# A mixture-of-experts block: routing's tables move into other buffers, and half of the second-layer weights are fetched in the attention

## The chip, the cores and the metric

The kernel runs as one program on one core of a Trainium2 chip. The time is that of one execution on the device, in microseconds (us). Three runs of the kernel before were timed: 463.49, 463.14 and 460.66 us, a median of 463.14 us. One further execution was profiled.

The engines have short names in the rows: PE is TensorE, the matrix engine (PEld its weight loads), DVE is VectorE, ACT is ScalarE, POOL is GpSimd and SP is SyncE, which here only issues transfers. A line number such as L1023 is a line of the kernel before.

## The reference

The input x has 16 sequences of 128 tokens of width 512, 2048 tokens in all; ctx has 16 x 128 rows of width 128. All is float32. Two residual steps follow one another:

- x = x + tanh(g_xattn) * (attention(layernorm(x), ctx, ctx) @ Wc.T + bc), with 16 query heads of width 32 that share 4 key and value groups.
- x = x + tanh(g_ffn) * ffn(layernorm(x)).

The ffn is a mixture of experts with a shared part:

```python
routing = softmax(x @ gate_w.T)                  # 16 experts
topw, sel = top_k(routing, 2); topw /= sum(topw) # each token goes to two experts
hmid = silu(x @ w1[e].T) * (x @ w3[e].T)         # per chosen expert, 128 wide
moe_out = sum over the two of topw * (hmid @ w2[e].T)
shared = sigmoid(x @ shared_gate_w.T) * ((silu(x @ ws_gate.T) * (x @ ws_up.T)) @ ws_down.T)
ffn = moe_out + shared
```

The weights of the first layer (w1 and w3 together) are 8 MB, those of the second layer (w2) 4 MB; here 1 MB is 1024 x 1024 bytes.

## The kernel before, in words

Each engine has its own instruction list, written out by hand in program order; engines wait for one another on semaphores only. Nothing is planned at run time. The work falls into five stages.

**Attention.** A software pipeline of 23 steps over the 16 sequences. In step i, SP issues the loads of the keys of sequence i and of x of sequence i + 2 and stores the normalised rows of sequence i - 5 to HBM; TensorE makes the scores of sequence i - 2, the transposes of i - 3, and the products of i - 4. The loads of the keys wait until the scores two sequences back are made (`load_keys`, L250). The weights of the shared part, 1 MB each, are issued by SP in steps 6 (two) and 8 (one).

**Routing.** After the last step, VectorE picks the two best experts of each token (L972 to L989), counts tokens by expert, and gives each token a place: the routed tokens are laid out in 40 tiles of 128 slots (NT = 40), each tile having two halves of 64 slots with an expert each. `place_k` (L1020, L1021) picks each token's place and tile out of tables by expert. Then two tables of ones and zeros are made, as bf16: `slot_hot` (L1023, one instruction over 32 x 128 elements a partition) and `tile_hot` (L1025, L1028, L1031, over 32 x 40 elements). TensorE multiplies the two (L562), 32 products into one bank; that gives the token of each slot. VectorE turns the result into indices (L1046 to L1048, `slot_token`), which releases both GpSimd's gathers and TensorE's next products.

**The shared part of the first 512 tokens** lies between and after these on TensorE: `shared_gate` (L491), `shared_up` (L498), `shared_down` (L507). It fills TensorE's time while VectorE routes.

**Routed tiles.** GpSimd gathers the 128 rows of a tile from HBM by index (L382) into a ring of three buffers, `gathered`; the gather of tile t waits until the rows of tile t - 3 are turned. TensorE turns the rows (`turn_tokens`, four transposes, L403), ScalarE copies them to SBUF (L761), TensorE multiplies by the expert's first-layer weights (`first_layer`, L599 and L602 for the two halves), ScalarE and VectorE apply silu and the product, and TensorE multiplies by the second-layer weights (`second_layer`, L613 and L615). Tiles go in pairs. The weights of a tile's second half are copied first to fixed places: by VectorE into `w13_second` (L1108), by ScalarE into `w2_second` (L766).

**The rest of the shared part**, tokens 512 to 2047, in split float32 parts (L637), with the routed results gathered back and added; then the stores.

The buffer `experts` (96 KB of each of the 128 partitions, 16 experts with 1536 floats each) holds the first-layer weights in its lower two thirds and the second-layer weights in its upper third. Before the weights are loaded, both parts serve as working space: the lower one for the attention, the upper one for routing's tables. For that reason SP issues the first-layer load (L300) when the attention is over, and the second-layer load (L303), all 4 MB in one transfer, only when VectorE has finished routing (`experts_done`, L1056). Before the first routed tile, TensorE waits for both loads (L572, L573), and ScalarE for the second (L751).

Of the kernel before, what the change touches and what calls it, by code (L numbers as in the profile page):

```python
# [53 lines left out]
def flamingo_block(nc, x, ctx, keys_t, g_xattn, g_ffn, wc_t, bc, gate_t, sgate_t, w13_t, w2_t, wsg_t, wsu_t, wsd_t,  # L54
# [8 lines left out]
    with ExitStack() as stack:  # L63
        def sb(name, shape, dt=F32):
            return stack.enter_context(nc.sbuf_tensor(name, shape, dt))
# [16 lines left out]
        shared = sb("shared", [P, 4 * D])  # L82
        gathered = sb("gathered", [P, RING, D])
# [9 lines left out]
        part_expert = sb("part_expert", [P, NT * PARTS], I32)  # L93
        w2_second = sb("w2_second", [P, 2, D])
# [25 lines left out]
        bias_out = own(D)  # L120
        neg_max = own(H)
# [9 lines left out]
        logitsT = own(B * P)  # L131
# [6 lines left out]
        tri_e = own(E * E)  # L138
        picked = own(TOPK * B * E).rearrange("p (k n) -> p k n", k=TOPK)
        picked_any = own(B * E // 2, BF16)  # L140
        count_e, tiles_e, start_e, end_e = own(E), own(E), own(E), own(E)
        tiles_int = own(E, I32)
        before = own(E * E)
        full_tiles = own(B * E)
        full_int = own(B * E, I32)
        place = own(B * E)
# [5 lines left out]

        slot_hot = logitsT.bitcast(BF16).rearrange("p (n s) -> p n s", n=TOPK * B)
        tile_hot_f32 = own(max(2 * D, TOPK * B * NT))
        tile_hot = tile_hot_f32[:, 0:TOPK * B * NT].bitcast(BF16).rearrange("p (n w t) -> p n w t", n=TOPK * B, w=2)
        xn = tile_hot_f32[:, 0:2 * D].rearrange("p (u n) -> p u n", u=2)
        token_f = own(NT)
        iota_s = own(NT * PARTS)
        passed = own(NT * PARTS * E)
        place_k = passed[:, 0:TOPK * B * E].rearrange("p (k n) -> p k n", k=TOPK)  # L160
        expert_f = own(NT * PARTS)
        gap = own(2 * B)
        assert used[0] <= E * (DC * 2 * I + D)
# [30 lines left out]
        w2_loaded = sem("w2_loaded")  # L194
        consts = sem("consts")
# [49 lines left out]
        def _(sp):  # L245
# [30 lines left out]
            for i in range(2, B + 5):  # L276
                if i < B:
                    load_keys(i)
                if i + 2 < B:
                    load_x(i + 2)  # L280
                if has(i, 5):
                    store_xn2(i - 5)
                if i in (3, 5, 7):
                    load_values((i - 1) // 2)
                if i == 4:
                    with nc.allow_non_contiguous_dma(reason="the gates"):
                        sp.wait_ge(gates_zeroed, 1)
                        sp.dma_start(gates[:, :, 0:E], gate_t.rearrange("(c p) e -> p c e", p=P)).then_inc(gates_loaded, 16)
                        sp.dma_start(gates[:, :, E:E + 1], sgate_t.rearrange("(c p) e -> p c e", p=P)).then_inc(gates_loaded, 16)
                if i == 6:  # L290
                    sp.dma_start(ws_gate[:, :, :], wsg_t.rearrange("(c p) n -> p c n", p=P)).then_inc(shared_loaded, 16)
                    sp.dma_start(ws_up[:, :, :], wsu_t.rearrange("(c p) n -> p c n", p=P)).then_inc(shared_loaded, 16)
                if i == 8:
                    sp.wait_ge(wc_lows, HG)
                    sp.dma_start(ws_down[:, :, :], wsd_t.rearrange("(c p) n -> p c n", p=P)).then_inc(shared_loaded, 16)
# [7 lines left out]
            sp.dma_start(experts[:, E * DC * 2 * I:], w2_t).then_inc(w2_loaded, 16)  # L303
# [96 lines left out]
        def _(pe):  # L400
# [160 lines left out]
            for n in range(TOPK * B):  # L561
                mm = pe.matmul(bank[2][:, 0:2 * NT], slot_hot[:, n, :], tile_hot[:, n, :, :].rearrange("p w t -> p (w t)"),  # L562
                               start=(n == 0), stop=(n == TOPK * B - 1))
# [9 lines left out]
            pe.wait_ge(w2_loaded, 16)  # L573

# [113 lines left out]
        def _(act):  # L688
# [62 lines left out]
            act.wait_ge(w2_loaded, 16)  # L751

# [64 lines left out]
        def _(dve):  # L817
# [201 lines left out]
            for table, result in ((place, slot_f), (full_tiles, tile_f)):  # L1019
                then(nc.vector.tensor_tensor(place_k, picked, table.unsqueeze(1).to_broadcast([P, TOPK, B * E]), ALU.mult))  # L1020
                then(nc.vector.tensor_reduce(result, place_k.rearrange("p k (b e) -> p k b e", b=B), AX.X, ALU.add))  # L1021
            hidden_shared(0, 1)
            nc.vector.tensor_tensor(slot_hot, slot_f.rearrange("p k b -> p (k b)").unsqueeze(2).to_broadcast([P, TOPK * B, P]),  # L1023
                                    iota_p.unsqueeze(1).to_broadcast([P, TOPK * B, P]), ALU.is_equal)
            then(nc.vector.tensor_tensor(tile_hot[:, :, 0, :], tile_f.rearrange("p k b -> p (k b)").unsqueeze(2).to_broadcast([P, TOPK * B, NT]),  # L1025
                                         iota_t.unsqueeze(1).to_broadcast([P, TOPK * B, NT]), ALU.is_equal))
            for k in range(TOPK):
                last = nc.vector.tensor_tensor(tile_hot[:, k * B:(k + 1) * B, 1, :], tile_hot[:, k * B:(k + 1) * B, 0, :],  # L1028
                                               iota_e[:, 0:B].unsqueeze(2).to_broadcast([P, B, NT]), ALU.mult)
            then(last)  # L1030
            nc.vector.tensor_scalar(tile_hot[:, :, 0, :], tile_hot[:, :, 0, :], own_p[:, 0:1], None,  # L1031
                                    ALU.mult).then_inc(hots_done, 1)
# [173 lines left out]
```

## Time and profile before

| | before |
|---|---|
| median of three runs | 463.14 us |
| lowest and highest | 460.66 and 463.49 us |
| the profiled execution | 463.18 us |
| its span on the core | 461.2 us |
| busy: PE, DVE, ACT, POOL | 415.0, 299.9, 224.0, 183.8 us |
| granted TensorE clock, mean | 0.989 |

The span runs from the first to the last instruction; 2.0 us of the profiled execution lie outside it. Busy times add up what an engine executed and say nothing about who waits for whom; for that the trace is asked for the chain of work that ended last, for the waits, and for stretches of time.

### The profile page before, as it was taken

How to read it: one execution, taken by the hardware profiler on the slowest of the kernel's cores; microseconds unless marked ns; L12 is line 12 of the kernel's file. 1: busy time of each engine (PE TensorE's matmuls, PEld its weight loads, DVE VectorE, ACT ScalarE, POOL GpSimd, SP SyncE). 2: the span in 40 equal slices, each digit the busy share in tenths (PEclk: the TensorE clock that was granted, in tenths of full speed). 3: DMA queues.
4: the chain of work that ended last, by engine and by line, in shares of the span. 5: the costliest groups of instructions: out<-in, count | busy, mean ns of one | idle time of the engine just before them, and what ended most of it. 6: DMA issues, size and time to landing. Idle time of an engine off the chain costs nothing.

```text
span 461.2 us, 9194 instructions
## 1 busy us (share of the span) xinstructions
PE 415.0 (90%) x2853; PEld 274.6 (60%) x2853; DVE 299.9 (65%) x681; ACT 224.0 (49%) x774; POOL 183.8 (40%) x200
## 2 busy tenths in 40 slices
PE   1587888888988896999699999999999999999997
PEld 1454666666656643444455565556555588888885
DVE  5668989899988736990346455655555887856513
ACT  2669998998899814100144434443444623112211
POOL 3747776777677600010332233223300277720000
PEclk9999999999999999899799999999999999999999
DMA  6423485332220107829334554455442377830202
GB/s 183 146 60 80 147 259 167 111 92 71 85 76 24 48 23 297 382 95 390 113 97 140 176 184 145 144 171 182 146 126 95 106 234 238 285 121 1 91 0 91
DMA packets 27550, 64.84 MB, mean 141 GB/s; under 512 B 5105, under 2 KB 7153, under 8 KB 27249
## 3 DMA queue, kind: packets, MB, share of 16 engines
q1 hardware_dynamic: 21744, 45.40, 28.3%
q0 software_dynamic: 5760, 18.88, 13.8%
q8 instruction: 24, 0.39, 0.3%
q14 instruction: 22, 0.17, 0.1%
HBM read 45.39 MB, written 18.87 MB: 139 GB/s over the span
## 4 chain that ended last, share of the span: by engine, by line
PE 67%; ACT 18%; DVE 6%; issue 4%; DMA 2%; SPq 1%; POOL 1%; ACTq 0%; DVEq 0%
PE bank L637 20%; PE bank L599 15%; ACT experts L696 14%; PE bank L403 8%; PE bank L613 7%; PE bank L456 4%; PE bank L507 3%; PE bank L491 2%; ACT experts L711 2%; PE bank L439 2%; DMA ws_down<-wc_t 2%; PE bank L498 2%; ACT xnT L705 1%; PE bank L470 1%; PE bank L588 1%
## 5 line engine op out<-in xcount | busy, mean ns | idle before, releaser
L696 ACT ACTIVATE experts<-bank,experts 128x128 f32<-128x128 f32 x256 | 90.5, 423 | 8.5 <-DVE experts L852 8.5
L382 POOL DMA_INDIRECT gathered<-xn_dram,slot_token x40 | 38.3, 957 | 128.0 <-PE bank L403 89.7
L346 POOL TENSOR_TENSOR experts<-experts 128x512 f32<-128x512 f32 x64 | 69.5, 1098 | 18.6 <-DVE experts L859 17.5
L599 PE MATMUL bank<-experts,shared 128*64 x320 | 74.5, 387 | 0.0
L602 PE MATMUL bank<-xnT,shared 128*64 128x256 f32 x320 | 74.5, 387 | 0.0
L696 ACT ACTIVATION_READ_ACCUMULATOR experts<-bank,experts 128x1 f32 x256 | 67.7, 265 | 0.0
L637 PE MATMUL bank<-x_parts,ws_parts 128*128 128x512 f32 x264 | 61.7, 391 | 0.0
L403 PE MATMUL bank<-ident,experts 128*128 128x128 f32 x320 | 49.0, 286 | 12.4 <-POOL experts L346 7.3
L599 PEld LDWEIGHTS bank<-experts,shared 128*64 128x64 f32 x320 | 42.7, 139 | 24.4 <-issue 4.3
L637 PEld LDWEIGHTS bank<-x_parts,ws_parts 128*128 128x128 f32 x264 | 49.6, 188 | 10.7 <-issue 0.5
L403 PEld LDWEIGHTS bank<-ident,experts 128*128 128x128 f32 x320 | 37.7, 145 | 23.3 <-POOL experts L346 9.7
L394 POOL DMA_INDIRECT experts<-y_dram,slot_row x32 | 33.2, 1037 | 35.7 <-DMA y_dram<-shared 26.2
L711 ACT ACTIVATE experts<-bank 128x512 f32<-128x512 f32 x64 | 36.8, 651 | 18.3 <-PE bank L403 18.3
L756 ACT ACTIVATE silu_c<-bank 128x128 f32<-128x128 f32 x40 | 11.1, 277 | 69.2 <-PE bank L602 69.2
L852 DVE TENSOR_REDUCE experts<-bank 128x4 f32<-128x512 f32 x64 | 42.2, 680 | 2.7 <-PE bank L456 2.7
L602 PEld LDWEIGHTS bank<-xnT,shared 128*64 128x64 f32 x320 | 42.8, 139 | 0.0
L1095 DVE TENSOR_TENSOR hid<-bank,silu_c 128x128 f32<-128x128 f32 x40 | 11.7, 291 | 46.5 <-ACT silu_c L756 46.4
L1108 DVE COPY xnT<-experts 128x1024 f32 x40 | 27.7, 694 | 18.1 <-issue 18.1
L613 PE MATMUL bank<-experts,hidT 128*64 x80 | 37.6, 593 | 0.0
L615 PE MATMUL bank<-w_second,hidT 128*64 128x512 f32 x80 | 37.6, 593 | 0.0
L439 PE MATMUL bank<-wc_high,oT_parts 128*128 128x512 f32 x64 | 27.8, 435 | 10.6 <-DVE oT_parts L865 10.6
L332 POOL TENSOR_TENSOR experts<-experts,minus_half 128x1 f32<-128x1 f32 x32 | 20.6, 643 | 36.0 <-DVE experts L894 22.0
(137 smaller groups left out, 729.3 us busy)
## 6 DMA issues: line engine op xcount, KB each, us to landing
y_dram<-shared SPq DMA_DIRECT2D x40, 256.0 KB, 2.3
xs<-x SPq DMA_DIRECT2D x16, 256.0 KB, 3.0
experts<-keys_t SPq DMA_DIRECT2D x64, 64.0 KB, 2.0
xn_dram<-experts SPq DMA_DIRECT2D x16, 256.0 KB, 3.1
experts<-w_t SPq DMA_DIRECT2D x1, 4096.0 KB, 14.9
out<-xs SPq DMA_DIRECT2D x16, 256.0 KB, 2.9
ws_down<-wc_t SPq DMA_DIRECT2D x1, 1024.0 KB, 7.7
experts<-ctx SPq DMA_DIRECT2D x4, 256.0 KB, 4.2
```

Source lines behind the costliest of these rows:

```text
L346: pool.tensor_tensor(p4, p4, s4, ALU.mult).then_inc(normed[j], 1)
L382: pool.indirect_dma_start(gathered[:, t % RING, :], None, xn_dram, bass.IndirectOffsetOnAxis(ap=slot_token[:, t:t + 1].bitcast(U32), axis= ...
L403: last = pe.transpose(dst[:, c * P:(c + 1) * P], src[:, c * P:(c + 1) * P], ident[:, :])
L439: pe.matmul(wc_bank[:, :], oT_parts[:, u, 0, j * P:(j + 1) * P], w[:, j, :], start=(j == 0 and w is wc_high), stop=False)
L599: pe.matmul(bank[4 + u][0:PW, 0:2 * I], xgT[:, u, c * P:at], w13[:, bass.ds(expert[t] * DC + c, 1), :], start=(c == 0), stop=(c == DC - 1) ...
L602: mm = pe.matmul(bank[4 + u][PW:P, 0:2 * I], xgT[:, u, at:(c + 1) * P], w13_second[u][:, c, :], start=(c == 0), stop=(c == DC - 1), tile_p ...
L613: pe.matmul(bank[2 + u][0:PW, :], hidT[:, u, 0:PW], w2[:, bass.ds(expert[t], 1), :], start=True, stop=True, tile_position=(0, 0))
L615: pe.matmul(bank[2 + u][PW:P, :], hidT[:, u, PW:P], w2_second[:, u, :], start=True, stop=True, tile_position=(0, PW)).then_inc(y_done, 1)
L637: mm = pe.matmul(into, left(l), right(r), start=(first and (l, r) == (0, 0)), stop=(last and r == 1))
L696: last = nc.scalar.activation(probs[:, h * P:(h + 1) * P], bank[j][:, g * P:(g + 1) * P], ACT.Exp, bias=neg_max[:, h:h + 1], accum_out=row ...
L711: nc.scalar.activation(probsT[:, j, :], turn[TURN_OF[j]][:, :], ACT.Copy).then_inc(pT_saved[j], 1)
L852: nc.vector.tensor_reduce(neg_max[:, j * NG:(j + 1) * NG], bank[j][:, :].rearrange("p (g t) -> p g t", g=NG), AX.X, ALU.max, negate=True). ...
```

## The change

The space in `experts` is laid out anew so that the upper half of the second-layer weights' place (experts 8 to 15) is free from the start:

- `slot_hot` is made in two tables of 16 x 128 elements, one in `gathered`, one in `w2_second` (which lies in front of `silu_c`, `hid` and `hidT`); `tile_hot` in two tables of 16 x 2 x 40, one in the place of `silu_c`, `hid` and `hidT`, one where the saved logits were; `place_k` lies in `w2_second`; `passed` lies over tables that are no longer read; `xn`, the attention's first normalised rows, moves to the lower part; `logitsT` is cut to the 512 columns that are used.
- VectorE makes `slot_hot`, the first half of `tile_hot` and its last scaling in two instructions each instead of one. The two multiplications of L1028 were two already.
- SP issues experts 8 to 15 of the second-layer weights, 2 MB, as four transfers of 512 KB in steps 9 to 12 of the attention, each behind that step's loads and store. The transfer at L303 keeps experts 0 to 7, 2 MB.
- TensorE (behind L573) and ScalarE (behind L751) wait for a second semaphore, `w2_early`.

The order of the instructions on every engine is otherwise unchanged. The core of the diff:

```diff
+        gathered_at = nc.sbuf_base
         gathered = sb("gathered", [P, RING, D])
...
+        second_at = nc.sbuf_base
         w2_second = sb("w2_second", [P, 2, D])
...
+        xn = own(2 * D).rearrange("p (u n) -> p u n", u=2)
...
-        logitsT = own(B * P)
+        tile_hot_1 = own(TOPK * B * NT // 2)
+        logitsT = tile_hot_1[:, 0:B // QUAD * P]
...
-        assert used[0] <= E * (DC * 2 * I + D)
+        assert used[0] <= E * DC * 2 * I + E // 2 * D
+
+        slot_hot = [nc.alloc_sbuf_tensor_at(f"slot_hot{k}", [P, B, P], BF16, offset=at)
+                    for k, at in enumerate((gathered_at, second_at))]
+        tile_hot = [nc.alloc_sbuf_tensor_at("tile_hot0", [P, B, 2, NT], BF16, offset=second_at + 2 * D * 4),
+                    tile_hot_1.bitcast(BF16).rearrange("p (n w t) -> p n w t", n=B, w=2)]
+        place_k = nc.alloc_sbuf_tensor_at("place_k", [P, TOPK, B * E], F32, offset=second_at)
...
+                if 9 <= i < 9 + QUAD:
+                    at, n = E // 2 * D + (i - 9) * (E // 2 // QUAD) * D, E // 2 // QUAD * D
+                    sp.dma_start(experts[:, E * DC * 2 * I + at:E * DC * 2 * I + at + n],
+                                 w2_t[:, at:at + n]).then_inc(w2_early, 16)
...
-            sp.dma_start(experts[:, E * DC * 2 * I:], w2_t).then_inc(w2_loaded, 16)
+            sp.dma_start(experts[:, E * DC * 2 * I:E * DC * 2 * I + E // 2 * D], w2_t[:, 0:E // 2 * D]).then_inc(w2_loaded, 16)
...
             pe.wait_ge(w2_loaded, 16)
+            pe.wait_ge(w2_early, 16 * QUAD)
...
             act.wait_ge(w2_loaded, 16)
+            act.wait_ge(w2_early, 16 * QUAD)
...
-            nc.vector.tensor_tensor(slot_hot, slot_f.rearrange("p k b -> p (k b)").unsqueeze(2).to_broadcast([P, TOPK * B, P]),
-                                    iota_p.unsqueeze(1).to_broadcast([P, TOPK * B, P]), ALU.is_equal)
-            then(nc.vector.tensor_tensor(tile_hot[:, :, 0, :], tile_f.rearrange("p k b -> p (k b)").unsqueeze(2).to_broadcast([P, TOPK * B, NT]),
-                                         iota_t.unsqueeze(1).to_broadcast([P, TOPK * B, NT]), ALU.is_equal))
             for k in range(TOPK):
-                last = nc.vector.tensor_tensor(tile_hot[:, k * B:(k + 1) * B, 1, :], tile_hot[:, k * B:(k + 1) * B, 0, :],
+                nc.vector.tensor_tensor(slot_hot[k][:, :, :], slot_f[:, k, :].unsqueeze(2).to_broadcast([P, B, P]),
+                                        iota_p.unsqueeze(1).to_broadcast([P, B, P]), ALU.is_equal)
+                last = nc.vector.tensor_tensor(tile_hot[k][:, :, 0, :], tile_f[:, k, :].unsqueeze(2).to_broadcast([P, B, NT]),
+                                               iota_t.unsqueeze(1).to_broadcast([P, B, NT]), ALU.is_equal)
+            then(last)
+            for k in range(TOPK):
+                last = nc.vector.tensor_tensor(tile_hot[k][:, :, 1, :], tile_hot[k][:, :, 0, :],
                                                iota_e[:, 0:B].unsqueeze(2).to_broadcast([P, B, NT]), ALU.mult)
             then(last)
-            nc.vector.tensor_scalar(tile_hot[:, :, 0, :], tile_hot[:, :, 0, :], own_p[:, 0:1], None,
-                                    ALU.mult).then_inc(hots_done, 1)
+            for k in range(TOPK):
+                last = nc.vector.tensor_scalar(tile_hot[k][:, :, 0, :], tile_hot[k][:, :, 0, :], own_p[:, 0:1], None, ALU.mult)
+            last.then_inc(hots_done, 1)
```

## Rows read from the trace of the kernel before

**Rows 1.** The page of the profile: the span, and the chain's shares by engine.
```profile
span 461.2 us, 9194 instructions
...
PE 67%; ACT 18%; DVE 6%; issue 4%; DMA 2%; SPq 1%; POOL 1%; ACTq 0%; DVEq 0%
```

**Rows 2.** The chain that ended last, 219 to 230 us: start, length, what ran.
```profile
219.04 2.21 issue
221.25 0.64 PE bank L403 x4
...
222.15 3.36 DMA gathered<-xn_dram,slot_token
...
225.55 1.11 PE bank L403 x4
...
227.29 0.42 PE bank L599
...
229.45 0.21 PE bank L599
```

**Rows 3.** SP's issues in order of time: start, length, line, transfer.
```profile
54.81 0.67 SPq L292 DMA_DIRECT2D ws_up<-wsu_t  x1
...
78.91 2.76 SPq L254 DMA_DIRECT2D experts<-keys_t  x4
...
206.23 0.33 SPq L303 DMA_DIRECT2D experts<-w_t  x1
```

**Rows 4.** DMA issues by line: count, KB each, median us from issue to landing.
```profile
experts<-w_t SPq DMA_DIRECT2D x1, 4096.0 KB, 14.9
...
ws_up<-wsu_t SPq DMA_DIRECT2D x1, 1024.0 KB, 11.1
...
experts<-w_t SPq DMA_DIRECT2D x1, 22.2
```

**Rows 5.** Window: length; busy us of PE, PEld, DVE, ACT, POOL; clock; DMA; GB/s.
```profile
260.00:300.00 40.00, 40.00 (x310) 23.50 (x308) 21.52 (x49) 16.76 (x36) 11.66 (x14) 1.00 0.51 165
```

**Rows 6.** Waits of TensorE, 229 us to the end: total, times, longest.
```profile
PE bank L403 <- ACT shared L761: 0.4, 1, 0.4
```

**Rows 7.** The chain through VectorE's tables, 181 to 200 us.
```profile
181.93 0.77 DVE experts L981 x2
...
185.17 0.18 DVE experts L1005
...
185.59 0.44 DVE experts L1007
...
192.19 4.33 DVE experts L1023
...
197.96 1.57 DVE experts L1028 x2
...
199.56 0.56 DVE experts L1031
```

**Rows 8.** The chain in the attention: three of the score products.
```profile
59.39 1.17 PE bank L456 x32
...
68.48 1.17 PE bank L456 x32
...
95.76 1.17 PE bank L456 x32
```

**Rows 9.** Waits of SP's queue over the whole run.
```profile
SPq L51 <- PE bank L456: 83.5, 14, 9.7
```

**Rows 10.** Busy us by window while the second-layer weights land.
```profile
205.00:220.00 15.00, 14.04 (x33) 6.00 (x32) 2.63 (x9) 0.00 (x0) 3.08 (x3) 1.00 0.82 331
```

**Rows 11.** Gathers of token rows, 205 to 260 us: issue to landing.
```profile
DMA to landing us min/median/max: 3.3/3.7/14.6
```

**Rows 12.** A window about the first-layer products' start: granted clock after POOL.
```profile
222.00:229.00 7.00, 5.43 (x24) 3.60 (x26) 1.01 (x2) 1.19 (x2) 3.90 (x4) 0.51 0.46 125
```

**Rows 13.** A window during routing: granted clock after POOL.
```profile
180.00:190.00 10.00, 7.63 (x29) 3.50 (x29) 8.88 (x44) 2.11 (x3) 0.00 (x0) 0.83 0.97 419
```

More of the change, by code:

```diff
@@ L138, in flamingo_block @@
         tri_e = own(E * E)
+        passed_at = used[0]
         picked = own(TOPK * B * E).rearrange("p (k n) -> p k n", k=TOPK)
+        before = own(E * E)
+        full_int = own(B * E, I32)
+        place = own(B * E)
+        assert used[0] - passed_at == NT * PARTS * E
+        passed = experts[:, passed_at:used[0]]
         picked_any = own(B * E // 2, BF16)
@@ L142, in flamingo_block @@
         tiles_int = own(E, I32)
-        before = own(E * E)
         full_tiles = own(B * E)
-        full_int = own(B * E, I32)
-        place = own(B * E)
         slot_f = own(TOPK * B).rearrange("p (k b) -> p k b", k=TOPK)
@@ L151, in flamingo_block @@
         own_p = own(1)
[L153 to L156, printed above, removed]
         token_f = own(NT)
         iota_s = own(NT * PARTS)
-        passed = own(NT * PARTS * E)
-        place_k = passed[:, 0:TOPK * B * E].rearrange("p (k n) -> p k n", k=TOPK)
         expert_f = own(NT * PARTS)
         gap = own(2 * B)
-        assert used[0] <= E * (DC * 2 * I + D)
+        assert used[0] <= E * DC * 2 * I + E // 2 * D
[4 more added lines that the diff above has]
+        place_k = nc.alloc_sbuf_tensor_at("place_k", [P, TOPK, B * E], F32, offset=second_at)
         hidT_s = shared[:, :].rearrange("p (i n) -> p i n", i=IC)
@@ L194, in flamingo_block @@
         w2_loaded = sem("w2_loaded")
+        w2_early = sem("w2_early")
         consts = sem("consts")
@@ L561, in _ @@
             for n in range(TOPK * B):
-                mm = pe.matmul(bank[2][:, 0:2 * NT], slot_hot[:, n, :], tile_hot[:, n, :, :].rearrange("p w t -> p (w t)"),
+                mm = pe.matmul(bank[2][:, 0:2 * NT], slot_hot[n // B][:, n % B, :],
+                               tile_hot[n // B][:, n % B, :, :].rearrange("p w t -> p (w t)"),
                                start=(n == 0), stop=(n == TOPK * B - 1))
@@ L1019, in _ @@
             for table, result in ((place, slot_f), (full_tiles, tile_f)):
-                then(nc.vector.tensor_tensor(place_k, picked, table.unsqueeze(1).to_broadcast([P, TOPK, B * E]), ALU.mult))
-                then(nc.vector.tensor_reduce(result, place_k.rearrange("p k (b e) -> p k b e", b=B), AX.X, ALU.add))
+                then(nc.vector.tensor_tensor(place_k[:, :, :], picked, table.unsqueeze(1).to_broadcast([P, TOPK, B * E]), ALU.mult))
+                then(nc.vector.tensor_reduce(result, place_k[:, :, :].rearrange("p k (b e) -> p k b e", b=B), AX.X, ALU.add))
```

## The prediction

> **What bounds the kernel now.** I read the page first: its chain of waits puts two thirds of the 461.2 us span on TensorE [rows 1]. So the question is where TensorE stands still, and which of that the change reaches. The change touches the hand-over from routing to the routed tiles; the chain of waits of that stretch shows it [rows 2]. TensorE ends `shared_down` (L507) at 219.04 us and the chain then has 2.21 us in which TensorE waits for no compute engine, until the first transposes of gathered rows at 221.25. What ends that wait is a transfer: SP issues the 4 MB of second-layer weights at 206.23 [rows 3] and they take 14.9 us to land [rows 4], which is 221.13, and TensorE's list has the wait for them just ahead of those transposes. A second wait follows, one that no weights explain: the gather of tile 3 goes into the ring buffer that tile 0's transposes free, is issued at 222.15 and lands 3.36 us later; only then come its transposes, 1.11 us, and the first-layer products at 226.66 [rows 2].
>
> From there on TensorE hardly stops. Between 260 and 300 us it is busy for all 40 us [rows 5], and from 229 us to the end the trace lists one wait of it, of 0.4 us [rows 6]. So a shift at the hand-over reaches the end of the run in full, and nothing later takes it back. The sum is made against the profiled execution: 461.2 us of span and 2.0 us around it, 463.18 us, which is 0.04 above the median of the three runs.
>
> **The wait for the weights.** With 2 MB at L303 instead of 4 MB, the landing comes sooner. Half of 14.9 us gives 213.7 us. The other end: 8 MB took 22.2 us and 4 MB 14.9 [rows 4], a slope of 1.8 us for each MB, so 2 MB would take 11.2 us and land at 217.5. Both ends lie ahead of 219.04; I take about 214, nearer to the first, since the slow 4 MB shared the engines with three gathers (below). So the wait goes, whichever end holds: 2.21 us less the 0.04 us that an ordinary hand-over between engines takes in this chain, **-2.17 us**. The wait for the gather of tile 3 stays, but starts earlier, because GpSimd's issue waits for tile 0's transposes and for nothing else; GpSimd has no work ahead of it.
>
> **VectorE's tables.** Three instructions become six, over the same elements. They lie on the path: TensorE's products at L562 start when the last of them is done, and what follows (tokens, `shared_down`, the gathers, L303 itself) starts later by as much. Two instructions of 256 elements take 0.77 us in the chain where one takes 0.44 [rows 7]; the second adds 0.33, of which 0.27 are its 256 elements at the pace of the 4096-element one (4.33 us, about 1.06 ns each). An added instruction thus costs 0.06 us. Three cost **+0.2 us**. From above, an instruction of 16 elements stands alone at 0.18 us [rows 7], so 0.5 us for three. Should the halves of the last scaling also fall to the pace of the multiplications (1.57 us for two of 640 elements, against 0.56 for the whole scaling of 1280 now [rows 7]), another 1.0 us comes on top: 1.5 us at most. From below, zero: no element is left out. I take 0.2, since back-to-back pairs are what the change makes.
>
> The Trainium skill, page "VectorE: DVE Perf Modes", section "The TRN2 errata — SBUF-src ops pay a fixed extra latency per instruction", speaks against splitting: small pieces each pay a fixed part, measured there at about 150 cycles of 0.96 GHz. By it the three cost 0.47 us, an estimate from that page, and the sum would end 0.27 us higher. The pair of 256 elements [rows 7] says that most of that part is hidden between neighbours.
>
> **The early fetch.** Four issues of some 0.4 us stand on SP's queue behind the loads and the store of steps 9 to 12; SP waits 83.5 us in all for the scores that free the key buffers [rows 9], so its issue time costs nothing. What is queued behind them are the next step's key loads, and these have room: the keys of sequence 9 are issued at 78.91 [rows 3] and first used by the score products at 95.76 [rows 8], 16.9 us later. A 512 KB transfer should land in less than the 11.1 us that 1 MB took right behind another [rows 4]. That one, `ws_up`, was issued at 54.81 [rows 3], so it was in flight, with `ws_gate` ahead of it, when the score products started at 59.39; the next started at 68.48, 9.09 us later, and from there to 95.76 there are three steps of 9.09 each without such a load [rows 8]. The data is there some 100 us before it is read. Zero; if the cover were gone, a step would be late by at most one landing, 11 us.
>
> **The added waits** on TensorE and ScalarE are for a count long reached. TensorE's costs at most the 0.04 us of an ordinary hand-over; ahead of the first tile that is on the path, and I put it at **+0.03**. Behind ScalarE's stands the copy of tile 0's rows, which waits for TensorE anyway. The moved buffers (`xn`, `logitsT`, `place_k`, `passed`) change no instruction's size: zero, since the same accesses go to other addresses of the same partitions; a gain is excluded for the same reason.
>
> The sum: -2.17 + 0.20 + 0.03 = -1.94, so 463.18 - 1.94 = **461.2 us**. This holds if TensorE's clock after the hand-over costs what it costs now.
>
> **The clock.** It does cost something. From 222 to 229 us the granted clock averages 0.51 [rows 12]: after the two waits TensorE ran at 1.2 GHz for nearly all of that. Tile 3's transposes took 1.11 us, tile 0's at full clock 0.64; and from 226.66 to about 228.9 the first-layer products took 0.42 us a pair instead of 0.21 [rows 2], so 1.1 us were lost there. Together 1.6 us on the path. The change removes the first of the two idle stretches and leaves the second, about 1.8 us after three tiles' transposes, so the clock may or may not fall.
>
> **Rivals.**
>
> *The clock stays up.* For it: the fall came right behind the 2.21 us wait, which goes; afterwards transposes follow the products at once. Against it: no dense products run between 219.3 and about 224.3 even then, and during routing the clock also fell, to a mean of 0.83 over 180 to 190 us, where TensorE was busy for 7.63 of 10 us [rows 13]. The time: 461.2 - 1.6 = 459.6 us.
>
> *The clock falls later and longer, and the kernel is slower.* The place is the first-layer products from 224.3 us on, which are dense and on the path, so each microsecond at half clock loses half of one. A low stretch as long as the present one, 6.8 us (0.49 below full, over 7 us, at half clock [rows 12]), wholly on those products loses 3.4 instead of 1.6: 463.0. It turns into a loss where more than 7.1 us of low clock fall there (twice 1.6 + 1.94). With one more stretch like that of routing (0.17 of 10 us, 3.4 us [rows 13]), 10.2 us, it loses 5.1: 463.18 - 1.94 + 3.5 = 464.7 us. For it: two low stretches are there today. Against it: today the clock was up again before the first pair of tiles had run its first-layer products, since those from 229.45 us on took 0.21 us [rows 2].
>
> *The wait is not for the weights alone.* Gathers of this stretch took up to 14.6 us to land against 3.7 in the middle [rows 11], so tiles 0 to 2 might be the late ones, and the wait would remain: 463.18 + 0.2 = 463.4 us. Against it: from 205 to 220 us 331 GB/s moved [rows 10], 5.0 MB in decimal units, of which the weights are 4.2 and three gathers 0.8. The gathers are slow because of the weights; with 2.1 MB less, the remaining 2.9 need some 9 us at that rate and are through by about 215.
>
> **How the numbers follow.** The sum with the clock as now has a chance of 0.55; the clock up, or half of that gain, 0.28; a later low stretch 0.10, of which 0.04 on the slower side; the remaining wait 0.05; something in the attention 0.02. The first case alone reaches from 460.9 (no cost of the tables) to 462.5 (1.5 us for them). The range takes in the clock's best case, 459.6, less another 0.8, half of the present loss, for low stretches elsewhere that may come or not (one of the three runs lies 2.5 us under the median), so 458.8, and reaches above to the later low stretch and the remaining wait, 463.5. A difference of 1% (4.6 us) is about what a measurement of this kernel can tell from none. Under 458.5 the forecast puts only the best of the clock cases, 0.09; above 467.8 only a mishap in the attention's steps, 0.02; the rest, 0.89, lies within 1%.
>
> **What would show it.** Right: the 2 MB transfer lands before `shared_down` ends, and the transposes follow within 0.1 us; the two `slot_hot` instructions and their neighbours together take 0.1 to 0.3 us more; score products stay 9.09 us apart in steps 9 to 13; the first-layer products start at 224 to 225 us instead of 226.66; and from there the two traces run parallel. Wrong: an idle stretch ahead of tile 0's transposes that a gather ends; attention steps over 9.2 us; or a granted clock below 1 across the first pairs for longer than now.

## The result

Twenty runs of each kernel on the same chip gave a median of 458.36 us for the changed kernel (454.62 to 463.08) and 460.98 us for the one before (457.49 to 464.1). The ratio is 0.9939 with a 95% interval of 0.9911 to 0.9967: 2.8 us faster, between 1.5 and 4.1. That ratio compares fast runs only and so leaves out three of the changed kernel's twenty (462.61, 463.01 and 463.08 us), each over 1.5% above its fastest; over all twenty the medians differ by 2.6 us and the means by 2.2, between 0.7 and 3.6. The forecast was 461.2 us within 458.8 to 463.5, and a shift of -1.94. The shift lies in the measured interval; the time lies 0.4 us below the range. The kernel before itself came out 2.2 us lower in these runs than the 463.14 on which the forecast stood; of its twenty runs, the first three among them, only three are longer than that.

The profiled execution of the changed kernel took 460.75 us, 2.43 less than the one before. The page's first line and the chain's shares, to be read beside [rows 1]:

```profile
span 459.0 us, 9203 instructions
...
PE 67%; ACT 18%; DVE 6%; issue 3%; DMA 2%; SPq 1%; POOL 1%; ACTq 0%; DVEq 0%
```

TensorE still holds two thirds of the chain; what shrank is the share of "issue", from 4% to 3%. The chain of the hand-over (start, length, what ran), to be read beside [rows 2]:

```profile
205.69 14.00 PE bank L518 x32
219.69 0.45 PE bank L414 x4
...
220.40 3.16 DMA gathered<-xn_dram,slot_token
...
223.61 1.11 PE bank L414 x4
224.72 0.62 PE bank L612
...
225.35 0.42 PE bank L612
...
226.63 0.21 PE bank L612
```

The 2.21 us of idle time are gone: `shared_down` (L518 here) ends at 219.69 and the transposes follow at once. The wait for tile 3's gather stays, 3.16 us, now from 220.40. The first-layer products (L612) start at 224.72 and take 0.42 us a pair only up to 226.6; before, they started at 226.66 and took 0.42 up to about 228.9. The transfers, to be read beside [rows 4] (KB each, us from issue to landing):

```profile
experts<-w_t SPq DMA_DIRECT2D x4, 512.0 KB, 4.9
experts<-w_t SPq DMA_DIRECT2D x1, 2048.0 KB, 9.0
```

VectorE's tables, in the chain, beside [rows 7]:

```profile
192.59 2.20 DVE slot_hot L1038
194.78 0.74 DVE tile_hot L1040
195.52 2.20 DVE slot_hot L1038
197.72 0.75 DVE experts L1040
...
200.08 0.39 DVE tile_hot L1048
200.47 0.31 DVE experts L1048
...
200.82 1.32 PE bank L573 x32
```

From the start of `slot_hot` to the first product that uses it, it now takes 8.23 us (192.59 to 200.82), before 7.98: +0.25. The two ends in the kernel before:

```profile
192.19 4.33 DVE experts L1023
...
200.17 1.40 PE bank L562 x32
```

To see what belongs to the change and what to the run, I cut each profiled execution at five marks: VectorE's copy of the logits (the attention's end), the first product with `slot_hot`, the end of `shared_down`, the first transposes of hidden rows, and the first shared product behind the routed tiles. Lengths in us; the stretch between the third and the fourth mark is called the hand-over below. "low" is the part of it at 1.2 GHz, worked out from the granted clock over it (twice what is missing to 1, times the length).

| profiled execution | logits at | to `slot_hot` products | `shared_down` end to hidden transposes | low | to shared products | to the end |
|---|---|---|---|---|---|---|
| before | 177.44 | 22.73 | 13.98 | 6.7 | 123.2 | 104.9 |
| changed | 177.83 | 22.99 | 11.15 | 3.3 | 123.3 | 104.9 |
| e1, tables only | 172.70 | 23.00 | 14.05 | 6.7 | 123.3 | 105.0 |
| e2, half load | 173.82 | 23.71 | 11.55 | 3.5 | 123.2 | 104.9 |
| e3, fetched twice | 174.35 | 23.97 | 14.29 | 6.9 | 123.2 | 105.1 |
| e4, change again | 174.15 | 23.01 | 11.47 | 3.4 | 123.2 | 105.2 |
| e5, gap filled | 178.23 | 23.02 | 10.24 | 0 | 123.2 | 104.9 |
| e6, products first | 177.11 | 23.08 | 12.32 | 0 | 125.9 | 105.0 |
| e7, some early products | 177.49 | 23.01 | 10.22 | 0 | 123.2 | 104.9 |
| e9, copies early too | 174.31 | 23.96 | 9.89 | 0 | 124.9 | 104.9 |
| e10, change, warm start | 173.54 | 23.83 | 11.65 | 3.5 | 123.2 | 104.9 |
| e11, tile 3 behind | 179.11 | 23.00 | 7.89 | 0 | 123.2 | 105.0 |
| e12, both | 172.39 | 22.99 | 7.95 | 0 | 123.5 | 104.9 |
| e13, before, warm start | 172.49 | 22.93 | 13.28 | 3.5 | 123.4 | 105.0 |

Between the second and third mark all fourteen have 18.86 or 18.87 us. Three things vary: when the attention ends, by up to 6.7 us, whatever the kernel; the hand-over, which the change is about; and, by up to 1 us, the ranking in front of the tables.

### The profile page after: what moved, and what is told of

It is laid out like the page before. It is cut to its first block, busy times and chain, and to the rows that moved or that the text cites. A ratio compares the mean times of both kernels' runs of the same rounds, so it can differ in the third digit from the quotient of the medians.

```text
span 459.0 us, 9203 instructions
## 1 busy us (share of the span) xinstructions
PE 412.5 (90%) x2853; PEld 273.9 (60%) x2853; DVE 300.1 (65%) x684; ACT 223.9 (49%) x774; POOL 183.8 (40%) x200
## 3 DMA queue, kind: packets, MB, share of 16 engines
HBM read 45.39 MB, written 18.87 MB: 140 GB/s over the span
## 4 chain that ended last, share of the span: by engine, by line
PE 67%; ACT 18%; DVE 6%; issue 3%; DMA 2%; SPq 1%; POOL 1%; ACTq 0%; DVEq 0%
PE bank L650 20%; PE bank L612 15%; ACT experts L709 14%; PE bank L414 8%; PE bank L626 7%; PE bank L467 4%; PE bank L518 3%; PE bank L502 2%; ACT experts L724 2%; PE bank L450 2%; DMA ws_down<-wc_t 2%; PE bank L509 2%; ACT xnT L718 1%; PE bank L481 1%; PE bank L601 1%
## 5 line engine op out<-in xcount | busy, mean ns | idle before, releaser
L612 PE MATMUL bank<-experts,shared 128*64 x320 | 74.2, 386 | 0.0
L612 PEld LDWEIGHTS bank<-experts,shared 128*64 128x64 f32 x320 | 42.6, 138 | 24.3 <-issue 4.3
```

What stands on the lines that cost most here:

```text
L612: pe.matmul(bank[4 + u][0:PW, 0:2 * I], xgT[:, u, c * P:at], w13[:, bass.ds(expert[t] * DC + c, 1), :], start=(c == 0), stop=(c == DC - 1) ...
```

## The experiments

Each run's kernel is the changed one with the edit shown, except e2 and e13, which start from the kernel before. Times are medians beside the kernel before on the same chip.

### e1: the tables without the early fetch

```diff
-                if 9 <= i < 9 + QUAD:
...
-                                 w2_t[:, at:at + n]).then_inc(w2_early, 16)
...
-            sp.dma_start(experts[:, E * DC * 2 * I:E * DC * 2 * I + E // 2 * D], w2_t[:, 0:E // 2 * D]).then_inc(w2_loaded, 16)
+            sp.dma_start(experts[:, E * DC * 2 * I:], w2_t).then_inc(w2_loaded, 16)
```

Both waits on `w2_early` go with it.

> The changed kernel without the early fetch: the tables stay moved and split, but the second-layer weights come again as one transfer of 4 MB behind routing. My theory (the gain is the wait for these weights, the price is three more VectorE instructions): the idle stretch of some 2.2 us ahead of tile 0's transposes is back, the two halves of slot_hot and what follows take 0.2 to 0.3 us longer than before, and the time is 0.2 to 0.3 us above the kernel before. Rival (the new layout itself is what helps, for example by other addresses): faster than before by 1 us or more.

Measured: 461.14 us over 12 runs against 460.1 over 35, ratio 1.0038 (0.9999 to 1.0077). The chain of e1 at the hand-over:

```profile
187.46 2.20 DVE slot_hot L1032
...
195.70 1.32 PE bank L569 x32
...
214.56 1.82 issue
216.38 0.64 PE bank L410 x4
```

The idle stretch is back, 1.82 us, and the hand-over takes 14.05 us. The tables take 8.24 us (187.46 to 195.70), as in the changed kernel. So the layout gains nothing by itself and costs 0.25 us; the rival falls. The whole time came out 1.0 us above before by the medians and 1.7 by the ratio, more than expected, but with an interval from 0 to 3.5 us it is too wide to show 0.25; the profile shows it.

### e2: the gain without its price

```diff
-            sp.dma_start(experts[:, E * DC * 2 * I:], w2_t).then_inc(w2_loaded, 16)
+            sp.dma_start(experts[:, E * DC * 2 * I:E * DC * 2 * I + E // 2 * D], w2_t[:, 0:E // 2 * D]).then_inc(w2_loaded, 16)
...
-                pe.matmul(bank[2 + u][0:PW, :], hidT[:, u, 0:PW], w2[:, bass.ds(expert[t], 1), :],
+                pe.matmul(bank[2 + u][0:PW, :], hidT[:, u, 0:PW], w2[:, t % 8:t % 8 + 1, :],
...
-                nc.scalar.activation(w2_second[:, t % 2, :], w2[:, bass.ds(expert, 1), :].rearrange("p a n -> p (a n)"),
+                nc.scalar.activation(w2_second[:, t % 2, :], w2[:, t % 8:t % 8 + 1, :].rearrange("p a n -> p (a n)"),
```

> The kernel before, with only experts 0 to 7 of the second layer loaded (2 MB behind routing); the second layer uses the weights of expert t modulo 8 for tile t, so experts 8 to 15 are left out. Tables and attention are those of before. My theory: this is the gain without its price, 2.2 us of wait gone and up to 0.8 us more from the clock and the third gather, so 2.2 to 3.0 us below before and 0.2 to 0.3 us below the changed kernel. Rival (the early transfers in the attention cost something): it is below the changed kernel by 0.6 us or more.

Measured: 458.82 us, ratio 0.9964 (0.9929 to 0.9999), the changed kernel beside it (e4) 458.96. Its hand-over takes 11.55 us, its tables 7.98 (189.55 to 197.53), so the 0.25 is gone there. The two medians differ by 0.1 us where 0.2 to 0.3 were expected; that the early transfers cost 0.6 us is not borne out, though the intervals would not exclude it. The next run speaks to that too.

### e3: fetched early and once more

```diff
-            sp.dma_start(experts[:, E * DC * 2 * I:E * DC * 2 * I + E // 2 * D], w2_t[:, 0:E // 2 * D]).then_inc(w2_loaded, 16)
+            sp.wait_ge(w2_early, 16 * QUAD)
+            sp.dma_start(experts[:, E * DC * 2 * I:], w2_t).then_inc(w2_loaded, 16)
```

> The changed kernel with the early fetch and, behind routing, all 4 MB once more: the price of tables and early fetch together, without the gain. My theory: the early fetch is free, so this stands within 0.3 us of the run with the tables alone, 0.2 to 0.3 us above before. Rival (early transfers delay the attention): above the run with the tables alone by 0.5 us or more, with attention steps over 9.2 us.

Measured: 461.35 us, ratio 1.0022 (0.9986 to 1.0057), 0.2 us above e1, as expected; but the difference of these two is known to no better than 1.7 us either way, so the times cannot tell the theory from its rival. By the medians both stand 1.0 to 1.3 us above the kernel before where 0.2 to 0.3 were expected. The steps decide: in the changed kernel's own chain the score products of the steps beside the early transfers start 9.09 us apart, as before [rows 8]. Two of them, on either side of the transfer issued at 91.17:

```profile
87.07 1.17 PE bank L467 x32
...
96.16 1.17 PE bank L467 x32
```

### e4: the change again

The changed kernel unedited.

> The changed kernel once more, on the same chip as the three others. My theory: 2.0 to 2.8 us below before. Rival (the measured gain is partly the luck of the clock in the runs shown so far): 1.0 us or less below before.

Measured: 458.96 us over 12 runs, ratio 0.9958 (0.9923 to 0.9994), 1.9 us below before, or 1.1 by the medians. That is between what the two theories had named, and its interval, 0.3 to 3.5 us, takes in both and the first result. The hand-over took 11.47 us.

### e5: the gap before tile 3 filled

```diff
                 for t in group(p):
                     turn_tokens(t)
+                    if t == 2:
+                        for _ in range(9):
+                            pe.matmul(bank[6][:, :], ones_bf[:, :], ones_bf[:, :].unsqueeze(1).to_broadcast([P, 4, P]), start=True, stop=True)
```

> The changed kernel with nine extra products (512 columns of ones, into a bank that nothing reads) on TensorE between the transposes of tiles 2 and 3, in the 2.0 us in which it waits for tile 3's gather; some 1.9 us of work. My theory (part of the unforeseen gain is the clock's low stretch, halved by the change; what is left still costs over 1 us): the granted clock stays at full through the first pair, tile 3's transposes take 0.64 instead of 1.11 us, the first-layer pairs 0.21 instead of 0.42, and from the end of shared_down to the first transposes of the hidden rows it takes 9.9 to 10.5 us instead of 11.15; 0.7 to 1.2 us below the changed kernel. Rival (the low stretch hides behind other waits): the stretch stays within 0.3 us of 11.15 whatever the clock does.

Measured: 457.16 us over four runs, ratio 0.9885 (0.9814 to 0.9955), too wide to price the filling; the stretch prices it. The hand-over, from the end of `shared_down` to the hidden transposes, in e5 and in the changed kernel (window, length, busy us of PE, PEld, DVE, ACT, POOL, clock, DMA, GB/s):

```profile
220.12:230.36 10.24, 9.15 (x65) 5.40 (x64) 5.77 (x10) 3.25 (x7) 4.62 (x5) 1.00 0.35 102
```

```profile
219.69:230.84 11.15, 8.32 (x57) 5.20 (x55) 5.77 (x10) 3.25 (x7) 4.61 (x5) 0.85 0.31 94
```

The clock stays at full, and the stretch is 0.91 us shorter although 2.1 us of useless products lie in it. So the clock's low stretch is on the path, and the remaining one costs about 0.9 us. A run below (e7) shows that it may also not come without any filling: 10.22 us, clock 1.00.

### e6 and e9: first-layer products ahead of tiles 2 and 3

e6 puts the products of the first pair ahead; e9 has VectorE's first two weight copies ahead of `add_shared(0)` as well.

```diff
+                if p == 1:
+                    for t in group(0):
+                        first_layer(t)
                 for t in group(p):
                     turn_tokens(t)
...
                 for t in group(p - 1):
-                    first_layer(t)
+                    if p != 1:
+                        first_layer(t)
```

And for e9 besides, on VectorE (the definitions of `copy_w13` move along):

```diff
+            dve.wait_ge(w13_loaded, 16)
+            for t in (0, 1):
+                copy_w13(t)
             add_shared(0)
...
-            dve.wait_ge(w13_loaded, 16)
-            for t in (0, 1):
-                copy_w13(t)
```

> The changed kernel with the first-layer products of tiles 0 and 1 ahead of the transposes of tiles 2 and 3 on TensorE. My theory (after the change the wait for the gather of tile 3 is what is late next, then VectorE's copies of the first-layer weights): no wait for a gather is left, the products start some 3.4 us after the end of shared_down instead of 5.0, when VectorE's copy of tile 0's weights is done, and the stretch to the first hidden transposes falls from 11.15 to 9 to 10 us. Rival (the gather is hidden anyway): that stretch stays above 10.8 us.

> As the run with the products first, and VectorE copies the first-layer weights of tiles 0 and 1 before it adds the shared part, while shared_down still runs. My theory: the products start within 2.2 us of the end of shared_down, the stretch to the first hidden transposes falls to 7 to 9 us, and the time is 2 to 4 us below the changed kernel. Rival (VectorE's additions, or ScalarE's copies of the rows, are late next and give it back): the stretch stays within 0.5 us of the run with the products first.

Measured: e6 463.99 us in its one run; e9 459.32 us over 10 runs, ratio 0.994 (0.9895 to 0.9986). Both missed. TensorE's waits in e6 and TensorE's transposes in e9 show where (an idle time stands in brackets with what ended it):

```profile
PE bank L612 <- DVE xnT L1129: 2.8, 1, 2.8
...
PE bank L414 <- DMA gathered<-xn_dram,slot_token: 2.3, 1, 2.3
```

```profile
222.05 1.09 PE L414 MATMUL bank<-ident,gathered 128*128 128x128 f32 x8
...
226.38 0.66 PE L414 MATMUL bank<-ident,gathered 128*128 128x128 f32 x4 [2.26 <-DMA gathered<-xn_dram,slot_token]
```

In e6 the products wait 2.8 us for VectorE's copy, as expected, and then the gather of tile 5 is late: it goes into the buffer of tile 2, whose transposes now come behind the products. The wait moved from tile 3, where TensorE stood for 2.0 us in the changed kernel, to tile 5, 2.3 us; the hand-over took 12.32 us. With the copies early (e9) the products start sooner and the wait for tile 5 is the same, 2.26 us. Behind it the clock falls in both, and now on dense products. In e9, where TensorE is busy all the time:

```profile
227.10:231.30 4.20, 4.20 (x24) 2.54 (x25) 0.73 (x3) 0.55 (x2) 0.94 (x1) 0.59 0.49 137
```

A granted clock of 0.59 over 4.2 us is 3.4 us at half pace, a loss of 1.7 us, and that is what the stretch to the shared products has more (124.9 against 123.2). So hand-over and routed tiles together take 134.8 us in e9, 134.4 in the changed kernel: nothing is left. In e6 that stretch has 2.7 us more, 1.7 of them from the clock by the same reckoning; the last microsecond I did not settle.

### e7: some products ahead of the first scores

```diff
+            for _ in range(10):
+                pe.matmul(wc_bank[:, :], ones_bf[:, :], ones_bf[:, :].unsqueeze(1).to_broadcast([P, 4, P]), start=True, stop=True)
             for i in range(STEPS):
...
                     scores(i - 2)
+                    if i == 2:
+                        for _ in range(24):
+                            pe.matmul(wc_bank[:, :], ones_bf[:, :], ones_bf[:, :].unsqueeze(1).to_broadcast([P, 4, P]), start=True, stop=True)
```

> The changed kernel with extra products (512 columns of ones, into a bank that nothing reads) on TensorE before the first scores (10) and behind them (24), where it otherwise waits for x, the norms and the first exponentials. My theory (the runs of one kernel differ by the moment at which the clock first rises: 30.9 us in the profile of before that the forecast stood on, 20 to 23 us in four others, and the attention ends 3 to 5 us later in the former): the clock rises by 15 us, the logits are copied at 172 us or earlier instead of 177.8, the runs spread over less than 4 us instead of 8, and the median is 1.5 to 4 us below the changed kernel's. Rival (the spread comes from the first loads): the copy of the logits stays above 174 us and the spread stays.

Measured: 459.39 us over 12 runs, ratio 0.9978 (0.9937 to 1.0018), the spread 457.24 to 463.59: no gain, and the logits at 177.49. That reads like the rival, but the clock did not do what the run was made for. It rose at 7.5 us and fell again at 17.8, after TensorE had waited in the next two steps; from 20 to 31 us it was low (same columns):

```profile
20.00:31.00 11.00, 9.42 (x42) 6.12 (x39) 6.57 (x15) 7.24 (x35) 5.85 (x7) 0.50 0.28 74
```

So this run is a case of the late rise, and a useful one: with the extra products but without the clock nothing is gained.

### e10 and e13: the early gaps filled throughout, after and before

As e7 with 29 instead of 24, and in the next two steps 3 more behind each of three transposes or `attend`, and 5 behind another, four gaps in all; one of them is shown:

```diff
                 if has(i, 4):
                     attend(i - 4)
+                    if i == 4:
+                        for _ in range(3):
+                            pe.matmul(wc_bank[:, :], ones_bf[:, :], ones_bf[:, :].unsqueeze(1).to_broadcast([P, 4, P]), start=True, stop=True)
```

> The changed kernel with extra products of ones on TensorE in all its early gaps (10 ahead of the first scores, 29 behind them, and 3 to 5 in each of five gaps of the next two steps). With the fewer ones of the run before, the clock rose at 7.5 us, fell again at 17.8 and came back at 31.4. My theory (the moment from which the clock stays up decides when the attention ends): it stays up from 10 us on, the logits are copied at 168 to 172 us instead of 177.8 (19.8 us of rise gave 172.7, 30.9 gave 177.4), the runs spread over 3 us or less apart from disturbed ones, and the median is 3 to 6 us below the changed kernel's. Rival (the early steps wait for the first loads and ScalarE, not for TensorE): the logits at 174 us or later although the clock is up.

> The kernel before with the same extra products as the changed kernel above. My theory (the forecast stood on a base with the clock risen late): 3 to 6 us below the kernel before, and with that spread gone the changed kernel with the extra products is 2.3 to 2.9 us faster than this one. Rival (the change also shifts the start of the run): the difference of the two is under 1.5 us or over 3.5 us.

Measured: e10 456.9 us (454.37 to 458.01), ratio 0.9923 (0.9888 to 0.9958); e13 458.11 us (455.32 to 461.78), ratio 0.996 (0.9921 to 0.9999); the kernel before beside them ranged from 457.57 to 464.35. The clock rose at 5.4 and 5.1 us and stayed up through the attention. The logits came at 173.54 and 172.49 us, both a little later than the expected 168 to 172. The gain is less than the 3 to 6 us expected, about 2 us, and the spread less narrow for e13 (6.5 us): the early clock explains a part of it, not all.

The difference of the two means (456.51 and 458.40, 12 runs each) is -1.9 us, with a 95% interval of -3.1 to -0.7: between the two theories, and neither is excluded. In this pair of profiles the kernel before had the shorter low stretch at its hand-over, 13.28 us against 13.98 to 14.29 in three others.

### e11 and e12: only tile 3 behind the products

e11 is e9 with tile 2 in its old place (shown without the lines that are as in e9); e12 has e11's edits and those of e10.

```diff
                 for t in group(p):
-                    turn_tokens(t)
+                    if t != 3:
+                        turn_tokens(t)
+                if p == 1:
+                    for t in group(0):
+                        first_layer(t)
+                    turn_tokens(3)
```

> The changed kernel with VectorE's first copies of first-layer weights ahead of its additions, and only the transposes of tile 3 behind the first-layer products of tiles 0 and 1; tile 2 keeps its place, so that the gather of tile 5 is issued early. My theory (in the two runs with both tiles behind, the wait came back at the gather of tile 5, 2.3 us, and the following pairs lost 1.7 to 2.7 us): no wait for a gather is left, from the end of shared_down to the first hidden transposes it takes 7 to 8.5 us instead of 11.15, and from there to the shared products behind the routed tiles 123.2 to 123.8; 2.5 to 4 us below the changed kernel. Rival (any tile taken out of its turn costs a pair later): the second stretch is 124.5 us or more and little is left of the gain.

> The two runs above in one: extra products early, and tile 3 behind. My theory: the two gains add, 6 to 10 us below the changed kernel's median, near 450 us. Rival (the gains share a cause): no better than the better of the two by more than 1 us.

Measured: e11 455.62 us over 12 runs, ratio 0.9907 (0.9864 to 0.9949); e12 452.67 us over 5 runs (452.39 to 453.9), ratio 0.9866 (0.982 to 0.9912). TensorE's row transposes in e11:

```profile
222.28 0.63 PE L414 MATMUL bank<-ident,gathered 128*128 128x128 f32 x4 [0.42 <-ACT shared L781]
...
226.78 1.09 PE L414 MATMUL bank<-ident,gathered 128*128 128x128 f32 x8
228.21 0.63 PE L414 MATMUL bank<-ident,gathered 128*128 128x128 f32 x4 [0.34 <-ACT shared L781]
```

No gather ends a wait in e11 any more (in e12 one does, for 0.4 us); the hand-over takes 7.89 us and nothing is given back (123.2 us to the shared products). e12 beats both kernels, 5.7 us below the changed one's first median, a little short of the 6 to 10 us expected. Against the kernel before beside them e10 gains 3.0 us, e11 4.3 and e12 7.2; the first two both hold the change's own gain, so these numbers are not to be added up. The rival asks whether e12 is more than 1 us below e11: the means differ by 3.0 us, between 1.3 and 4.7, so a shared cause is refuted. That the two gains add exactly is not shown. e11's own twelve runs fall into two groups, six from 452.8 to 454.6 us and five from 458.4 to 458.8, with one at 456.7 between them; its profile, at 458.76, is of the upper one, with the logits at 179.11. The five runs of e12, from 452.4 to 453.9, lie with the lower group, and its profile has both gains: the logits at 172.39 and a hand-over of 7.95 us.

## Why the forecast missed

**The step that failed is the base.** The forecast took the profiled execution, 463.18 us, as the kernel's time because it stood 0.04 us over the median of three runs. It was a late case of something that varies from run to run: when TensorE's clock first rises. The chain through the first steps shows it by the pace of the same eight products, which read the projection weights. The kernel before (late), the changed kernel (late), e7 (late, in spite of its extra products) and e12 (early), some with the score products (x32) ahead of them and behind:

```profile
19.15 2.09 PE bank L456 x32
...
26.65 3.78 PE bank L439 x8
...
32.55 1.10 PE bank L456 x32
...
37.37 2.11 PE bank L439 x8
```

```profile
18.98 2.09 PE bank L467 x32
...
26.49 3.78 PE bank L450 x8
...
32.92 1.10 PE bank L467 x32
```

```profile
25.99 3.78 PE bank L450 x8
```

```profile
18.68 1.22 PE bank L467 x32
...
23.58 2.12 PE bank L450 x8
...
27.51 1.10 PE bank L467 x32
```

3.78 us is the pace of the low clock: in e7 these products lie in the window above with a granted clock of 0.50. At full clock they take 2.12, and one step on, with the clock up, 2.11 in the kernel before too. The scores ahead of them start at nearly the same time, 18.68 in e12 and 18.98 in the changed kernel; by the scores that follow them e12 is ahead by 5.4 us (27.51 against 32.92), and it still is at the copy of the logits:

```profile
172.39 0.44 DVE L1009 COPY experts<-bank 128x272 f32<-128x272 f32 x1 [0.75 <-PE bank L569]
```

In the changed kernel that copy starts at 177.83. In all fourteen profiles the logits come at 172.4 to 174.4 us where the clock was up for good by 23 us, and at 177.1 to 179.1 us where it rose at 30 us or later; before was of the second kind, at 30.9. The first loads, the rival of e7, have a smaller part. The chain leads from them to the scores that start between 18.35 and 20.43 us, a difference of 2.1; from that start the logits take 153.7 us in e10, e12 and e13, 154.4 to 155.5 where the clock rose at 19.8 to 23 us, and 158.3 to 159.0 where it rose for good at 30 us or later, a difference of up to 5.3.

The forecast read a mean granted clock of 0.989 and looked only at the two low stretches that the trace records; it should have asked why three runs of one kernel differ by 2.8 us, and whether its profile was an ordinary one. Filling the early gaps moved the rise to 5 or 6 us (e10, e12, e13), where no profile without these products has it, and the logits with it, so the cause is shown for the attention's end. It is not the whole of the spread, since e13 still spread over 6.5 us. What is left goes with the mean granted clock of each run, that is with the low stretches further on: at 1.000 e10 has 454.4 us and e13 455.3; at 0.995 or 0.996 they have 454.8 to 457.0 and 457.2 to 458.0; at 0.992 or 0.993, 456.8 to 458.0 and 457.8 to 459.9; e13's longest run, 461.8, has 0.989.

With the 460.98 us measured for the kernel before as its base, the forecast's own sum gives 459.04, inside its range and 0.7 above the changed kernel's median. (By the sum's terms, the first case without a cost of the tables starts at 463.18 - 2.17 = 461.0, not at the 460.9 that the prediction names; nothing rests on it.)

**The wait for the weights.** Right: -2.17 forecast, and no wait is left. 2 MB, issued at 206.88, landed after 9.0 us, at 215.9, between the two bounds (213.7 and 217.5); e1 and e3 brought 1.82 and 1.90 us of it back.

**VectorE's tables.** Right: +0.2 forecast, +0.25 measured in the changed kernel, e1 and e4, so 0.08 us for an added instruction. By the Trainium skill's page "VectorE: DVE Perf Modes", section "The TRN2 errata — SBUF-src ops pay a fixed extra latency per instruction", the estimate was 0.47; the trace does not agree for instructions that follow one another with nothing between, and the measurement decides. The halves of the scaling kept their pace: 0.39 and 0.31 us.

**The early fetch.** Right: steps at 9.09 us, 4.9 us for each 512 KB. **The added waits**: no cost to be seen.

**The clock at the hand-over** was a second, smaller miss. The sum let it cost what it cost before, 1.6 us. With the wait gone it was low for 3.3 to 3.5 us in four of the five profiles that have the change's hand-over (changed, e2, e4, e10), and in e7 not at all. With the 4 MB load behind routing it was low for 6.7 to 6.9 us in before, e1 and e3, and for 3.5 in e13. The hand-over itself: 13.28 to 14.29 us with the wait, 10.22 to 11.65 without; the means, 13.90 and 11.21, differ by 2.69. Less the 0.25 for the tables that is 2.4 us gained, against the 1.94 of the sum. So the term that was put at zero, a change in what the clock costs at the hand-over, is about -0.5. Base and this term together are 2.7 of the 2.8 us by which the changed kernel's median lies under the forecast; as the low stretch varies from profile to profile, the 0.5 is the less certain of the two.

**The rivals.** The clock staying up came true in part: the low stretch was halved in four profiles and gone in one. Its price holds: 1.6 us were worked out against the low stretch of the kernel before, and 13.98 - 2.14 - 1.6 is 10.24 us of hand-over (2.14 is the removed wait less the 0.03 for the added one), where e5 and e7 have 10.24 and 10.22. Against the changed kernel's other profiles that is 0.9 to 1.4. A later low stretch, wholly on dense products, did not show with the change alone; it showed in e6 and e9, where 3.4 us of it cost 1.7, half its length, as the prediction had priced it. The gathers were not what TensorE waited for at tile 0; with 2 MB beside them they landed after 8.6 us at most instead of 14.6 [rows 11].

## What to carry to other kernels

Before a forecast of half a per cent, find out what the runs of the unchanged kernel differ in: compare the start times of one late instruction over several profiles, and take the shift, not the time, from a single one. A wait that is removed on the matrix engine can be worth more than its length when the clock fell behind it (here about 2.7 us of hand-over for a wait of 2.2); price both. And when a wait for a ring buffer is to be hidden by a new order, look which later transfer needs the buffer of the step that was moved: the same wait came back two tiles on, until only the one late tile was moved.

## What was not expected of the hardware

The clock column shows 1.00 up to the first change that a trace records, also where products go at half pace: in the changed kernel the window from 20 to 31 us reads

```profile
20.00:31.00 11.00, 9.42 (x50) 6.21 (x46) 6.57 (x15) 7.21 (x35) 5.85 (x7) 1.00 0.26 72
```

while the same eight products take the 3.78 us that they take in e7 at a recorded 0.50. The Trainium skill, page "TensorE: Matmul & The Clock Gate", Part 1, says that the low clock is the default state and that activity releases it. These rows agree with the first, 3.78 us against 2.12 before any change is recorded; e10 and e13 agree with the second, as the extra products brought the rise forward from 31.9 and 30.9 us to 5.4 and 5.1. The ranking in front of the tables also varies: where the clock fell within 6 us of the copy of the logits, with the ranking products still ahead of it (e2, e3, e9, e10), the stretch to the `slot_hot` products took 23.7 to 24.0 us, and 22.7 to 23.1 where it fell later or not at all.
